# One-core graph network kernel: the attention's mix as two rounded products per tile, target one-hots on ScalarE

## The chip, the cores and the metric

The kernel runs on one core of a Trainium2 chip. The metric is the device time of one execution in microseconds (us); the median of three runs before the change is 1675.29 us. TensorE does the matrix products, VectorE (DVE) and ScalarE (ACT) the elementwise work, GpSimd (POOL) issues the indexed gathers, SyncE (SP) the plain loads and stores. Each engine works through its own instructions in order and waits on semaphores for the others.

## What is computed

Four graph layers on 1250 nodes of 1024 features and 21250 edges that are sorted by target, each added to its input and normalised. The change lies in the second, an attention layer:

```python
xl = (x @ Wl).reshape(n, H, D)          # H = 4 heads, D = 64
xr = (x @ Wr).reshape(n, H, D)
msg = xl[src] + xr[dst]
act = jnp.where(msg > 0, msg, NEG_SLOPE * msg)
e = jnp.einsum('ehd,hd->eh', act, att)
m = jax.ops.segment_max(e, dst, num_segments=n)
p = jnp.exp(e - m[dst])
denom = jax.ops.segment_sum(p, dst, num_segments=n)
alpha = p / (denom[dst] + 1e-16)
out = jax.ops.segment_sum(alpha[..., None] * xl[src], dst, num_segments=n)
```

The last sum, over the edges of each target, is "the mix" here. Its weighted rows `p * xl[src]` are in f32.

## The kernel before

`attention_stage` cuts the nodes into 20 sub-blocks of 63 targets. A sub-block `j` has a window of 1280 edges, ten tiles of 128, which are handled as five pairs; pair `i` is the pair `q = i % 5` of sub-block `j = i // 5`, called q0 to q4. All engines run the same loop over `i`, each with its own list of what it does at which `q`, and that written order is all that sets the order of the work.

For each pair, in turn:

- TensorE, `messages(i)`: turns the gathered rows `got` (L1076) and adds the target's row by a product with the one-hots `hot_t` (L1081), in PSUM. It waits until VectorE has taken the pair two before.
- ScalarE, `scale(i)` (L1176): the slope times the message, into `scaled`.
- VectorE, `bend(i)` (L1234): the larger of message and `scaled`, into `bent`.
- ScalarE, `bend(i)` (L1184): `bent` rounded, into `bent_r`.
- TensorE, `score(i)`, two pairs later: scores of each edge (L1099), and spread over all targets for the maximum (L1093, L1105).
- VectorE, `take_max(i)` (L1240), two pairs later.

For each sub-block, one sub-block behind the pairs, VectorE does `take_best` (L1246 to L1258) and, for a still earlier sub-block, `finish` (L1290 to L1302) in q1, `find_edges` (L1265, the one-hots `hot` by edge) in q2, `clamp` (L1273) and `weigh` of the first five tiles (L1280) in q3, and `weigh` of the other five in q4. In q0 it makes `hot_t` for the next sub-block: `find_nodes` (L1225), one comparison of 1280 targets with the node number of each partition. ScalarE does `exponentials` in q3: `keep` (L1191), and the weights of all ten tiles (L1197) in the last column of `weighted`. TensorE does `take_shift` in q3 (L1117, L1121: the new maximum is taken off the scores), and the mix (L1136) of the sub-block two back: tile 0 in q0, tile 1 in q1, tiles 2 and 3 in q2, tiles 4 to 9 in q3 around the shift. A mix tile is one f32 product: `hot` (126 columns of it) stays in the array and 260 columns of `weighted` stream through; a profile shows it as two records. `weighted` has two buffers of ten tiles.

"Rounded" below is the type F32R, which TensorE streams in one record per product; f32 takes two. SyncE loads the targets `dst_wide` of a later sub-block once `hot_t` of two before is made; GpSimd refills a third of `got` once `weigh` has read it. At the very start TensorE runs filler products (L1145), rounded, 256 columns wide, with 126 columns of weights.

## Time and profile before

| | us |
|---|---|
| median of 3 runs | 1675.29 (1672.97 to 1675.77) |
| profiled execution | 1674.77 |
| its span | 1673.0 |
| TensorE busy in the span | 1516.2 (91%) |
| VectorE busy | 840.0 (50%) |
| ScalarE busy | 437.1 (26%) |
| GpSimd busy | 321.2 (19%) |
| mean granted clock of TensorE | 0.966 of full speed |

The attention stage takes about 350 us of the span, from about 352 to 702 us. The shares above are means over stages with different limits; what counts for this change is who waits for whom in that stage. Busy times come from one profiled execution. Matrix products overlap in the array, so what one costs is read from start to next start, not from its duration; consecutive instructions of VectorE overlap a little as well.

### The profile page before, as it was taken

Reading aid. Unit: us, or ns where it says so; the run is one execution under the profiler, and the core shown is the slowest. Engines: PE = TensorE matmul, PEld = TensorE weight load, DVE = VectorE, ACT = ScalarE, POOL = GpSimd, SP = SyncE. Lnnn points to the kernel's source line nnn. Section 1 sums busy time; section 2 is a strip of 40 time slices with the busy share of each in tenths; the row PEclk is TensorE's granted clock in tenths of the full one; section 3 lists DMA queues with packets and bytes.
Section 4 is the critical chain, followed back from the end, with each engine's and each line's share of the span. In section 5 each row is a group of like instructions: output and inputs, shape, how many; then the busy total and the mean of one; then the engine's idle time right before and its main releaser. Section 6 shows DMA issues by size and latency. Waiting matters only on the chain.

```text
span 1673.0 us, 21286 instructions
## 1 busy us (share of the span) xinstructions
PE 1516.2 (91%) x8273; PEld 1305.9 (78%) x8273; DVE 840.0 (50%) x1264; ACT 437.1 (26%) x757; POOL 321.2 (19%) x321
## 2 busy tenths in 40 slices
PE   0898799959999999766999999999999999999995
PEld 0787688859999999644888877888888888888884
DVE  6897665537888788586133354332111333332222
ACT  3672332223333333244111122121111311211110
POOL 3000000037776666054000000000000010000000
PEclk9997999979999999887999999999999999999998
DMA  0365243344444444265122234224222342333231
GB/s 24 106 175 189 99 131 111 97 141 122 146 129 140 144 127 123 81 234 195 57 108 82 82 111 154 104 92 145 108 82 82 114 167 101 117 120 108 106 111 59
DMA packets 99038, 197.38 MB, mean 118 GB/s; under 512 B 24614, under 2 KB 58686, under 8 KB 98938
## 3 DMA queue, kind: packets, MB, share of 16 engines
q1 hardware_dynamic: 75834, 121.19, 22.2%
q0 software_dynamic: 23104, 74.83, 13.0%
q8 instruction: 66, 1.08, 0.3%
q14 instruction: 34, 0.28, 0.1%
HBM read 142.05 MB, written 53.92 MB: 117 GB/s over the span
## 4 chain that ended last, share of the span: by engine, by line
PE 50%; DVE 3%; DMA 1%; ACT 1%; DVEq 1%; issue 1%; POOL 0%; POOLq 0%; ACTq 0%
PE layers_y_ps L1606 31%; PE layers_sum_ps L1569 17%; PE layers_turn_ps L1588 2%; DMA layers_raw<-in_L_gnn_W_self 1%; DVE layers_y L603 1%; DVEq L1759 1%; ACT layers_w_hi L1654 1%; DVE layers_w_lo L1721 0%; ACT layers_plain L1680 0%; DMA layers_raw<-in_L_gnn_W_up 0%; DMA layers_counts<-counts_d 0%; DVE layers_ln_stats L597 0%; DVEq L598 0%; DVE layers_turned_lo L1729 0%; DVE layers_y L1758 0%
## 5 line engine op out<-in xcount | busy, mean ns | idle before, releaser
L1057 POOL DMA_INDIRECT attention_got<-xl_d,attention_src x200 | 218.5, 1093 | 404.3 <-DMA attention_src<-in_src_held 314.4
L1606 PE MATMUL layers_y_ps<-layers_w_hi,layers_turned_hi 128*128 128x512 f32 x840 | 269.4, 402 | 12.9 <-DVE layers_turned_lo L1729 11.4
L1729 DVE TENSOR_TENSOR layers_turned_lo<-layers_turn_ps,layers_turned_hi 128x1024 fp32r<-128x1024 f32 (+1 forms) x60 | 65.3, 1089 | 426.5 <-ACT layers_turned_hi L1664 426.5
L1606 PE MATMUL layers_y_ps<-layers_w_lo,layers_turned_hi 128*128 128x512 f32 x840 | 262.5, 394 | 0.0
L1606 PE MATMUL layers_y_ps<-layers_w_hi,layers_turned_lo 128*128 128x512 f32 x840 | 261.9, 393 | 0.0
L1569 PE MATMUL layers_sum_ps<-layers_parts_hi,layers_counts 128*128 128x512 f32 x600 | 187.4, 394 | 8.4 <-POOL layers_parts_lo L1516 5.1
L1606 PEld LDWEIGHTS layers_y_ps<-layers_w_hi,layers_turned_hi 128*128 128x128 f32 x840 | 155.6, 192 | 44.0 <-DVE layers_turned_lo L1729 13.3
L1606 PEld LDWEIGHTS layers_y_ps<-layers_w_lo,layers_turned_hi 128*128 128x128 f32 x840 | 160.3, 191 | 34.5
L1569 PE MATMUL layers_sum_ps<-layers_parts_lo,layers_counts 128*128 128x512 f32 x600 | 186.5, 392 | 0.0
L1606 PEld LDWEIGHTS layers_y_ps<-layers_w_hi,layers_turned_lo 128*128 128x128 f32 x840 | 159.9, 190 | 34.0
L1569 PEld LDWEIGHTS layers_sum_ps<-layers_parts_hi,layers_counts 128*128 128x128 f32 x600 | 114.0, 190 | 32.8 <-issue 5.5
L1664 ACT ACTIVATE layers_turned_hi<-layers_turn_ps 128x1024 fp32r<-128x1024 f32 (+1 forms) x60 | 54.9, 915 | 300.7 <-PE layers_turn_ps L1588 300.7
L1569 PEld LDWEIGHTS layers_sum_ps<-layers_parts_lo,layers_counts 128*128 128x128 f32 x600 | 113.9, 190 | 24.0
L1764 DVE TENSOR_TENSOR layers_y<-layers_y_ps,layers_side 128x1024 f32<-128x1024 f32 x50 | 61.2, 1224 | 128.7 <-PE layers_y_ps L1606 126.6
L1099 PEld LDWEIGHTS attention_score_ps<-edges_att_pick,attention_bent 128*128 128x128 f32 x800 | 104.8, 191 | 4.8
L1136 PE MATMUL attention_mix_ps<-attention_weighted,attention_hot 128*126 128x260 f32 x400 | 106.8, 391 | 0.9 <-DVE attention_weighted L1280 0.9
L1184 ACT ACTIVATE attention_bent_r<-attention_bent 128x512 fp32r<-128x512 f32 x100 | 62.7, 627 | 135.2 <-DVE attention_bent L1234 132.2
L1099 PE MATMUL attention_score_ps<-edges_att_pick,attention_bent 128*128 128x4 f32 x800 | 94.9, 242 | 0.0
L1240 DVE TENSOR_REDUCE attention_pair_max<-attention_spread_ps 128x2 f32<-128x512 f32 x100 | 68.2, 682 | 41.7 <-PE attention_spread_ps L1105 41.6
L1234 DVE TENSOR_TENSOR attention_bent<-attention_message_ps,attention_scaled 128x512 f32<-128x512 f32 x100 | 68.2, 682 | 14.0 <-ACT attention_scaled L1176 14.0
L1136 PEld LDWEIGHTS attention_mix_ps<-attention_weighted,attention_hot 128*126 128x126 f32 x400 | 68.1, 188 | 8.1 <-DVE attention_weighted L1280 1.3
L1176 ACT ACTIVATE attention_scaled<-attention_message_ps 128x512 f32<-128x512 f32 x100 | 58.5, 585 | 57.5 <-PE attention_message_ps L1081 57.2
...
## 6 DMA issues: line engine op xcount, KB each, us to landing
...
```

What stands on the lines that cost most here:

```text
L1057: pool.indirect_dma_start(got[s][:, t, :], None, xl_d, bass.IndirectOffsetOnAxis(src[s][:, t:t + 1], 0))\
L1099: nc.tensor.matmul(score_ps[j % 2][:, 2 * q + u, :], bent[c][:, k * PAIR + u * P:k * PAIR + (u + 1) * P], g["att_pick"][:, k, :], start=(q ...
L1136: last = nc.tensor.matmul(mix_ps[j % 2][:, :, :].rearrange("p h d -> p (h d)"), hot[j % 2][:, t:t + 2, :].rearrange("p t n -> p (t n)"), w ...
L1176: nc.scalar.activation(scaled[b][:, :], message_ps[b][:, :, :].rearrange("p k e -> p (k e)"), ACT.Copy, scale=SLOPE).then_inc(scaled_ready, 1)
L1184: nc.scalar.activation(bent_r[c][:, :], bent[c][:, :], ACT.Copy).then_inc(bent_r_ready, 1)
L1234: nc.vector.tensor_tensor(bent[c][:, :], message_ps[b][:, :, :].rearrange("p k e -> p (k e)"), scaled[b][:, :], ALU.max).then_inc(bent_rea ...
L1240: nc.vector.tensor_reduce(pair_max[j % 2][:, q, :], spread_ps[i % 2][:, :, :], AX.X, ALU.max)\
L1569: last = nc.tensor.matmul(sum_ps[:, a:a + HALF], counts[:, k, :], part[:, k, a:a + HALF], start=(i == 0), stop=(i == len(order) - 1))
L1606: last = nc.tensor.matmul(y_ps[n % 2][:, a:a + HALF], rows_in[:, k, :], w[:, begin + k, a:a + HALF], start=(k == 0 and p == 0), stop=(k == ...
L1664: nc.scalar.activation(hi.rearrange("p b n -> p (b n)"), turn_ps[:, 0:width], ACT.Copy)\
L1729: nc.vector.tensor_tensor(lo.rearrange("p b n -> p (b n)"), turn_ps[:, 0:width], hi.rearrange("p b n -> p (b n)").bitcast(F32), ALU.subtract)\
L1764: nc.vector.tensor_tensor(out, product, side[:, :], ALU.add).then_inc(y_ps_free, 1)
```

## The change

The mix becomes two rounded products per tile that add into the same sum: one with the high part of the weighted rows (rounded to F32R), one with the low part (what the rounding left). ScalarE makes the high part by a copy, VectorE the low part by a subtraction. `weighted` becomes one buffer of five tiles, `weighted_hi` and `weighted_lo` one buffer of ten tiles each, and the exponentials of a sub-block come in two pieces, one per half. The one-hots `hot_t` are made by ScalarE: the absolute distance of node and target, and then `relu(1 - distance)`; VectorE's comparison goes. The functions `node_distance`, `weights` and `weighed_part` (of ScalarE and of VectorE) are new.

```diff
-        hot = slots("hot", [P, SUB_TILES + 1, SUB])
-        weighted = slots("weighted", [P, SUB_TILES, HEADS, HEAD_DIM + 1])
+        hot = slots("hot", [P, SUB_TILES + 1, SUB], F32R)
+        weighted_hi = m.sb("weighted_hi", [P, SUB_TILES, HEADS, HEAD_DIM + 1], F32R)
+        weighted_lo = m.sb("weighted_lo", [P, SUB_TILES, HEADS, HEAD_DIM + 1], F32R)
+        weighted = m.sb("weighted", [P, PAIRS_HELD, HEADS, HEAD_DIM + 1])
...
             def mix(j, tiles):
                 for t in tiles:
                     if t % PAIRS_HELD == 0:
-                        pe.wait_ge(weighed, 2 * j + t // PAIRS_HELD + 1)
+                        pe.wait_ge(weighed_low, 2 * j + t // PAIRS_HELD + 1)
...
-                    last = nc.tensor.matmul(mix_ps[j % 2][:, :, :].rearrange("p h d -> p (h d)"),
-                                            hot[j % 2][:, t:t + 2, :].rearrange("p t n -> p (t n)"),
-                                            weighted[j % 2][:, t].rearrange("p h d -> p (h d)"), start=(t == 0),
-                                            stop=(t == SUB_TILES - 1))
+                    for part in (weighted_hi, weighted_lo):
+                        last = nc.tensor.matmul(mix_ps[j % 2][:, :, :].rearrange("p h d -> p (h d)"),
+                                                hot[j % 2][:, t:t + 2, :].rearrange("p t n -> p (t n)"),
+                                                part[:, t].rearrange("p h d -> p (h d)"),
+                                                start=(t == 0 and part is weighted_hi),
+                                                stop=(t == SUB_TILES - 1 and part is weighted_lo))
+                    if t == PAIRS_HELD - 1:
+                        last.then_inc(mixed_half, 1)
...
+            def weights(j, half):
+                tiles = slice(half * PAIRS_HELD, (half + 1) * PAIRS_HELD)
                 act.wait_ge(clamp_ready, j + 1)
-                if j >= 2:
-                    act.wait_ge(mixed_in, j - 1)
-                nc.scalar.activation(weighted[b][:, :, :, HEAD_DIM], clamped[b][:, :, :], ACT.Exp)\
+                if j or half:
+                    act.wait_ge(weighed_low, 2 * j + half)
+                nc.scalar.activation(weighted[:, :, :, HEAD_DIM], clamped[j % 2][:, tiles, :], ACT.Exp)\
                     .then_inc(exp_ready, 1)
+            def weighed_part(j, half):
+                tiles = slice(half * PAIRS_HELD, (half + 1) * PAIRS_HELD)
+                act.wait_ge(weighed, 2 * j + half + 1)
+                if j:
+                    act.wait_ge(mixed_in if half else mixed_half, j)
+                nc.scalar.activation(weighted_hi[:, tiles].rearrange("p t h d -> p (t h d)"),
+                                     weighted[:, :, :, :].rearrange("p t h d -> p (t h d)"), ACT.Copy)\
+                    .then_inc(weighed_high, 1)
+            def node_distance(j):
...
+                nc.scalar.activation(hot_t[s][0:2 * SUB, :].rearrange("p (t e) -> p t e", e=P),
+                                     dst_wide[j % 2][0:2 * SUB, :].rearrange("p (e t) -> p t e", e=P), ACT.Abs,
+                                     bias=g["node"][0:2 * SUB, j:j + 1], scale=-1.0).then_inc(distance_ready, 1)
+            def find_nodes(j):
+                act.wait_ge(distance_ready, j + 1)
+                nc.scalar.activation(hot_t[j % 3][0:2 * SUB, :], hot_t[j % 3][0:2 * SUB, :].bitcast(F32), ACT.Relu,
+                                     bias=g["one"][0:2 * SUB, :], scale=-1.0).then_inc(hot_t_ready, 1)
...
-            for i in range(LAST + PAIRS_HELD):
+            for i in range(LAST + PAIRS_HELD + 2):
                 j, q = i // PAIRS_HELD, i % PAIRS_HELD
                 if i < LAST:
                     scale(i)
-                if q == 3 and j >= 1:
+                if q == 3 and 1 <= j <= SUBS:
                     exponentials(j - 1)
+                    weights(j - 1, 0)
                 if i < LAST:
                     bend(i)
+                if q == 4 and 1 <= j <= SUBS:
+                    weighed_part(j - 1, 0)
+                    weights(j - 1, 1)
+                if q == 0 and 2 <= j <= SUBS + 1:
+                    weighed_part(j - 2, 1)
+                if q == 1 and j + 1 < SUBS:
+                    node_distance(j + 1)
+                if q == 2 and j + 1 < SUBS:
+                    find_nodes(j + 1)
...
+            def weighed_part(j, half):
+                tiles = slice(half * PAIRS_HELD, (half + 1) * PAIRS_HELD)
+                dve.wait_ge(weighed_high, 2 * j + half + 1)
+                nc.vector.tensor_tensor(weighted_lo[:, tiles].rearrange("p t h d -> p (t h d)"),
+                                        weighted[:, :, :, :].rearrange("p t h d -> p (t h d)"),
+                                        weighted_hi[:, tiles].bitcast(F32).rearrange("p t h d -> p (t h d)"),
+                                        ALU.subtract).then_inc(weighed_low, 1)
...
-                if q == 0 and j + 1 < SUBS:
-                    find_nodes(j + 1)
+                if q == 0 and 2 <= j <= SUBS + 1:
+                    weighed_part(j - 2, 1)
...
                 if q == 4 and 1 <= j <= SUBS:
+                    weighed_part(j - 1, 0)
                     weigh(j - 1, 1)
```

On VectorE, from the first `weigh` in q3 to the extra work of the next q0, a sub-block before has (with the numbers of the buffers, and in brackets the semaphores waited for):

```order
L1280 TENSOR_TENSOR attention_weighted0<-attention_got1,attention_weighted0 128x20x64 [waits attention_hot_ready,attention_exp_ready]
L1234 TENSOR_TENSOR attention_bent2<-attention_message_ps1,attention_scaled1 128x512 [waits attention_scored,attention_scaled_ready]
L1240 TENSOR_REDUCE attention_pair_max1<-attention_spread_ps1 128x2 [waits attention_scored]
L1280 TENSOR_TENSOR attention_weighted0<-attention_got1,attention_weighted0 128x20x64 [waits attention_hot_ready,attention_exp_ready]
L1234 TENSOR_TENSOR attention_bent0<-attention_message_ps0,attention_scaled0 128x512 [waits attention_scored,attention_scaled_ready]
L1240 TENSOR_REDUCE attention_pair_max1<-attention_spread_ps0 128x2 [waits attention_scored]
L1225 TENSOR_SCALAR attention_hot_t1<-attention_dst_wide1,edges_node 126x1280 [waits attention_shifted,attention_dst_wide_ready1]
```

and now:

```order
L1317 TENSOR_TENSOR attention_weighted<-attention_got1,attention_weighted 128x20x64 [waits attention_hot_ready,attention_exp_ready]
L1271 TENSOR_TENSOR attention_bent2<-attention_message_ps1,attention_scaled1 128x512 [waits attention_scored,attention_scaled_ready]
L1277 TENSOR_REDUCE attention_pair_max1<-attention_spread_ps1 128x2 [waits attention_scored]
L1326 TENSOR_TENSOR attention_weighted_lo<-attention_weighted,attention_weighted_hi 128x1300 [waits attention_weighed_high]
L1317 TENSOR_TENSOR attention_weighted<-attention_got1,attention_weighted 128x20x64 [waits attention_hot_ready,attention_exp_ready]
L1271 TENSOR_TENSOR attention_bent0<-attention_message_ps0,attention_scaled0 128x512 [waits attention_scored,attention_scaled_ready]
L1277 TENSOR_REDUCE attention_pair_max1<-attention_spread_ps0 128x2 [waits attention_scored]
L1326 TENSOR_TENSOR attention_weighted_lo<-attention_weighted,attention_weighted_hi 128x1300 [waits attention_weighed_high]
```

A subtraction that waits for ScalarE's copy stands ahead of the second `weigh` in q4, and another takes the place of the comparison in q0.

On ScalarE, from `keep` in q3 to the rounding of the next q1, a sub-block before has:

```order
L1191 ACTIVATE attention_keep1<-attention_score_ps1 63x2x2 [waits attention_out_ready,attention_shifted]
L1197 ACTIVATE attention_weighted1<-attention_clamped1 128x40 [waits attention_mixed_in,attention_clamp_ready]
L1184 ACTIVATE attention_bent_r0<-attention_bent0 128x512 [waits attention_scored,attention_bent_ready]
L1176 ACTIVATE attention_scaled0<-attention_message_ps0 128x512 [waits attention_bent_ready,attention_message_ready]
L1184 ACTIVATE attention_bent_r1<-attention_bent1 128x512 [waits attention_scored,attention_bent_ready]
L1176 ACTIVATE attention_scaled1<-attention_message_ps1 128x512 [waits attention_bent_ready,attention_message_ready]
L1184 ACTIVATE attention_bent_r2<-attention_bent2 128x512 [waits attention_scored,attention_bent_ready]
L1176 ACTIVATE attention_scaled0<-attention_message_ps0 128x512 [waits attention_bent_ready,attention_message_ready]
L1184 ACTIVATE attention_bent_r0<-attention_bent0 128x512 [waits attention_scored,attention_bent_ready]
```

and now, from the copy in q4 to the second one-hot instruction in the next q2 (in q3 the order is as before):

```order
L1215 ACTIVATE attention_weighted_hi<-attention_weighted 128x1300 [waits attention_mixed_half,attention_weighed]
L1207 ACTIVATE attention_weighted<-attention_clamped1 128x20 [waits attention_weighed_low,attention_clamp_ready]
L1183 ACTIVATE attention_scaled1<-attention_message_ps1 128x512 [waits attention_bent_ready,attention_message_ready]
L1191 ACTIVATE attention_bent_r0<-attention_bent0 128x512 [waits attention_scored,attention_bent_ready]
L1215 ACTIVATE attention_weighted_hi<-attention_weighted 128x1300 [waits attention_mixed_in,attention_weighed]
L1183 ACTIVATE attention_scaled0<-attention_message_ps0 128x512 [waits attention_bent_ready,attention_message_ready]
L1191 ACTIVATE attention_bent_r1<-attention_bent1 128x512 [waits attention_scored,attention_bent_ready]
L1224 ACTIVATE attention_hot_t1<-attention_dst_wide0,edges_node 126x1280 [waits attention_shifted,attention_dst_wide_ready0]
L1183 ACTIVATE attention_scaled1<-attention_message_ps1 128x512 [waits attention_bent_ready,attention_message_ready]
L1191 ACTIVATE attention_bent_r2<-attention_bent2 128x512 [waits attention_scored,attention_bent_ready]
L1230 ACTIVATE attention_hot_t1<-attention_hot_t1,all_one 126x1280 [waits attention_distance_ready]
```

Four instructions of 1280 or 1300 columns now stand between the rounding of one pair and the `scale` of the next, in q4, q0, q1 and q2; in q4 the second piece of the exponentials stands there too and waits for VectorE's subtraction.

## Rows read from the trace of the kernel before

**Rows 1.** Busy times in one sub-block (first line: columns; x: instructions; PEclk: granted clock).

```profile
core 0: us, PE busy (x) PEld busy (x) DVE busy (x) ACT busy (x) POOL busy (x), PEclk, DMA share, GB/s
482.02:498.10 16.08, 16.08 (x121) 15.08 (x120) 13.23 (x26) 5.98 (x12) 10.95 (x11) 1.00 0.46 136
```

**Rows 2.** Waits in 350:700 us: in total, times, longest.

```profile
DVE attention_pair_max L1240 <- PE attention_spread_ps L1105: 41.6, 20, 2.4
```

**Rows 3.** VectorE in order of time: start, us, what, [idle before <-releaser].

```profile
492.34 0.68 DVE L1234 TENSOR_TENSOR attention_bent<-attention_message_ps,attention_scaled 128x512 f32<-128x512 f32 x1
...
494.85 0.67 DVE L1234 TENSOR_TENSOR attention_bent<-attention_message_ps,attention_scaled 128x512 f32<-128x512 f32 x1
...
498.92 0.68 DVE L1234 TENSOR_TENSOR attention_bent<-attention_message_ps,attention_scaled 128x512 f32<-128x512 f32 x1
...
500.84 0.68 DVE L1234 TENSOR_TENSOR attention_bent<-attention_message_ps,attention_scaled 128x512 f32<-128x512 f32 x1
...
503.81 0.69 DVE L1240 TENSOR_REDUCE attention_pair_max<-attention_spread_ps 128x2 f32<-128x512 f32 x1 [2.19 <-PE attention_spread_ps L1105]
...
505.82 0.68 DVE L1234 TENSOR_TENSOR attention_bent<-attention_message_ps,attention_scaled 128x512 f32<-128x512 f32 x1
...
507.02 1.48 DVE L1280 TENSOR_TENSOR attention_weighted<-attention_got,attention_weighted 128x1280 f32<-128x1280 f32 x1
508.42 0.68 DVE L1234 TENSOR_TENSOR attention_bent<-attention_message_ps,attention_scaled 128x512 f32<-128x512 f32 x1
```

**Rows 4.** TensorE in order of time, filler and mix, each with what follows.

```profile
390.11 0.63 PE L1145 MATMUL attention_mix_ps<-edges_att_wide,edges_mask 128*126 128x256 f32 x4
390.58 0.60 PE L1076 MATMUL attention_message_ps<-all_ident,attention_got 128*128 128x128 f32 x4
...
496.55 1.04 PE L1136 MATMUL attention_mix_ps<-attention_weighted,attention_hot 128*126 128x260 f32 x4
497.43 0.60 PE L1076 MATMUL attention_message_ps<-all_ident,attention_got 128*128 128x128 f32 x4
```

**Rows 5.** Groups of VectorE by line and shape: xcount | busy us, mean ns of one.

```profile
L1280 DVE TENSOR_TENSOR attention_weighted<-attention_got,attention_weighted 128x1280 f32<-128x1280 f32 x40 | 59.3, 1486 | 0.3 <-ACT attention_weighted L1197 0.3
...
L1225 DVE TENSOR_SCALAR attention_hot_t<-attention_dst_wide,edges_node 126x1280 fp32r<-126x1280 int32 x20 | 27.8, 1391 | 0.8 <-DMA attention_dst_wide<-in_dst_held 0.8
L1735 DVE TENSOR_TENSOR layers_parts_lo<-layers_x,layers_parts_hi 128x1024 fp32r<-128x1024 f32 x20 | 24.3, 1215 | 0.0
```

**Rows 6.** Groups of ScalarE by line and shape.

```profile
L1184 ACT ACTIVATE attention_bent_r<-attention_bent 128x512 fp32r<-128x512 f32 x100 | 62.7, 627 | 135.2 <-DVE attention_bent L1234 132.2 <-PE attention_spread_ps L1105 3.0
...
L1667 ACT ACTIVATE layers_parts_hi<-layers_x 128x1024 fp32r<-128x1024 f32 x20 | 21.0, 1051 | 0.0
L1680 ACT ACTIVATE layers_plain<-layers_y,all_root 128x1024 f32<-128x1024 f32 x10 | 11.5, 1150 | 25.6 <-DVE layers_y L603 25.6
...
L1197 ACT ACTIVATE attention_weighted<-attention_clamped 128x40 f32<-128x40 f32 x20 | 5.5, 275 | 10.4 <-DVE attention_clamped L1273 10.4
```

**Rows 7.** ScalarE and VectorE in order of time, hand-offs between them.

```profile
493.06 0.63 ACT L1184 ACTIVATE attention_bent_r<-attention_bent 128x512 fp32r<-128x512 f32 x1 [1.48 <-DVE attention_bent L1234]
493.60 0.58 ACT L1176 ACTIVATE attention_scaled<-attention_message_ps 128x512 f32<-128x512 f32 x1
...
670.47 0.58 ACT L1176 ACTIVATE attention_scaled<-attention_message_ps 128x512 f32<-128x512 f32 x1
...
671.09 0.69 DVE L1234 TENSOR_TENSOR attention_bent<-attention_message_ps,attention_scaled 128x512 f32<-128x512 f32 x1 [0.58 <-ACT attention_scaled L1176]
```

**Rows 8.** TensorE in order of time after a wait in a later stage.

```profile
998.44 0.72 PE L1606 MATMUL layers_y_ps<-layers_w_hi,layers_turned_hi 128*128 128x512 f32 x2 [3.40 <-DVE layers_turned_lo L1729]
```

**Rows 9.** Busy times and granted clock of the stretch that follows (columns as in rows 1).

```profile
998.40:1002.00 3.60, 3.56 (x10) 2.82 (x11) 3.45 (x3) 2.10 (x3) 0.53 (x1) 0.59 0.39 146
```

**Rows 10.** VectorE in order of time at the end of the attention stage.

```profile
682.70 0.68 DVE L1234 TENSOR_TENSOR attention_bent<-attention_message_ps,attention_scaled 128x512 f32<-128x512 f32 x1
...
698.43 0.42 DVE L1302 TENSOR_TENSOR attention_mixed<-heads_summed,attention_inverse 63x256 f32<-63x256 f32 x1
```

33 lines of the change are left out of this document (16 added, 17 removed).

## The prediction

> **What bounds the kernel now.** The chain that ended last names only the later dense layers, so I read the attention stage by itself. It runs from about 352 to 702 us, in 20 sub-blocks of five pairs of edge tiles. The busy times of one whole sub-block in the middle come first [rows 1]: TensorE is busy 16.08 of 16.08 us at granted clock 1.00, VectorE 13.2, ScalarE 6.0. TensorE sets the period. The list of waits agrees: VectorE's large wait is the 41.6 us in 20 pieces at `take_max` for TensorE's scores [rows 2], while ScalarE's is the 132.2 us for VectorE's `bend` (L1184 in [rows 6]). The third view is VectorE in order of time over one sub-block [rows 3]. Call the pairs of a sub-block q0 to q4, and let each step run from one `bend` to the next: q0 2.51 (492.34 to 494.85), q1 4.07, q2 1.92, q3 4.98 and q4 2.60, together 16.08. Of the q3 step 2.19 is the wait for TensorE. Without it VectorE needs 13.9 us, 87% of the period. So TensorE is the bound, but VectorE is close behind, and the change gives VectorE more.
>
> **What the change gives: TensorE.** A mix tile is today one f32 product in two records; four records take 0.88 us (496.55 to 497.43 [rows 4]), so 0.44 per tile. The nearest row for one rounded product with a 126-column weight is the filler: four of 256 columns take 0.47 us (390.11 to 390.58), 0.12 each; by the 0.63 us until the last of them ends it is 0.16 each, the dearer bound. Two products of 260 columns then cost 0.24 to 0.32 per tile; I take 0.24, since the mix runs in a row as the filler does. Ten tiles give back 2.0 us per sub-block (1.2 by the dear end): TensorE needs 14.1 of 16.08.
>
> **VectorE.** Removed: `find_nodes`, 1.39 us busy [rows 5], 1.31 with the 0.08 that it shares with its neighbour. Added: two subtractions of 128x1300. Nearest rows are 128x1024 in the same form, 1.215, and `weigh`, 128x1280, 1.486 [rows 5]: 1.50 us each, 1.42 from start to next start, since a `weigh` of 1.48 is followed by the next `bend` after 1.40 (507.02 to 508.42 [rows 3]), the same 0.08. VectorE's own work becomes 13.9 - 1.31 + 2 x 1.42 = 15.4 us. Even with no wait at all the new bound would be 15.4, not 14.1. `weigh` itself stays two instructions of the same size.
>
> **ScalarE.** Added per sub-block: two copies of 128x1300 (the high part of each half), `node_distance` and the new `find_nodes`, and the exponentials in two pieces. A copy of 512 takes 0.627 and one of 1024 takes 1.051 [rows 6], 0.83 ns per element: 1.28 us for 1300. With a per-partition operand 1024 take 1.150 instead of 1.051, so the two of 1280 cost about 1.35 each. That is 5.3 us more on an engine busy 6.0 of 16.08: by busy time it fits. But ScalarE works in its written order, and that order interlocks with VectorE's: `scale`, then VectorE's `bend`, then ScalarE's rounding `bend`. So I add up each step with its hand-offs.
>
> Fixed offsets, all from a `bend` that starts at 0: ScalarE's rounding starts at 0.72 (492.34 to 493.06), its next instruction can start 0.54 later at 1.26 (493.06 to 493.60 [rows 7]), a hand-off from ScalarE to VectorE takes 0.04 (670.47 + 0.58 to 671.09), and VectorE's `take_max` holds it from 0.60 to 1.20.
>
> - q0, before 2.51: the high copy runs from 1.26 to 2.54, the subtraction starts at 2.58 and holds VectorE until 4.00. VectorE waits 1.38 of this. `find_nodes` is gone from here. New step 4.00.
> - q1, before 4.07: `take_best` and `finish` keep VectorE; `node_distance` (1.26 to 2.61) and the next `scale` are done by 3.1. The cover is 4.07 long, so even a `node_distance` of 2.2 us costs nothing. Step 4.07.
> - q2, before 1.92: the second one-hot instruction runs from 1.26 to 2.61, the next `scale` can start at 2.52 and ends at 3.10, so the next `bend` starts at 3.14. Step 3.14; `find_edges` covers only up to 1.92.
> - q3, before 4.98: the 2.19 us for TensorE go, because TensorE is no longer behind. `clamp` from 0.60, `take_max` from 0.72, `weigh` from 1.32, next `bend` at 2.72. Step 2.72. The `keep` wait is covered: the shift products start some 2.3 us into q1 and are done before q2 is half over.
> - q4, before 2.60: again copy and subtraction, 2.58 to 4.08. The second half's exponentials now share one buffer with the first, so they wait for that subtraction: 4.12 to 4.38 (0.275 for the 40 columns of today [rows 6], slightly less for 20). The second `weigh` starts at 4.42 and holds VectorE until 5.82. Step 5.82. Queued behind the exponentials on ScalarE is the next `scale`; it ends at 4.9, in time.
>
> Sum: 4.00 + 4.07 + 3.14 + 2.72 + 5.82 = 19.75 us against 16.08, **+3.67 per sub-block**. As a cross-check: VectorE's work 15.4 plus four waits of 1.38, 1.22, 1.38 and 0.34 makes 19.7.
>
> TensorE then has about 5.6 us idle per sub-block. The longest piece is at the first mix tile of the next sub-block, which waits for the subtraction of q4: some 3.3 us. The trace shows what such a gap does to the clock: after a wait of 3.40 us the next 3.6 us ran at a granted clock of 0.59, that is mostly at 1.2 GHz [rows 8, 9]. A half-speed stretch of that length costs TensorE 1.7 us; it still has about 2.3 us idle ahead of the shift products and more than 2 us between the shift's end and `keep`. I count zero.
>
> The gather, the loads and the stores: `weighed` still frees the gathered rows twice per sub-block, three slots deep, and GpSimd works 10.9 of 16.08 us [rows 1]; with 19.75 it has more room. SyncE's load of the targets waits for the one-hots, which come two pairs later in a longer sub-block and are used one sub-block after; the cover is a whole period. Zero.
>
> **The sum.** From the first `bend` of sub-block 2 to that of sub-block 19 are 17 periods: +62. The first two carry little of the new work and start bound by the gather: +2.5, between 0 and 5. The last sub-block up to its last `bend`: 13.48 before (16.08 - 2.60), 13.93 after: +0.4. The end, 682.70 to 698.85 [rows 10], is 16.15 long: there the copy and subtraction stand bare three times and the second `weigh` waits for the first subtraction. The last `take_max` moves from 3.2 to 8.6 after that `bend`, the clamp follows 4.3 later instead of 4.7, and from the clamp to the end the chain is weigh 1.5, copy 1.3, subtraction 1.5, exponentials 0.3, weigh 1.5, copy 1.3, subtraction 1.5 and two `finish` of 1.8, with its hand-offs 13.0 against 8.2: +9.8. Together +75. The profiled execution took 1674.77 (span 1673.0), half a microsecond under the median of 1675.29, so about **1749**.
>
> Bounds of the prices: copy 1.24 to 1.40 (just under the slope, or as if it had an operand per partition), subtraction 1.43 to 1.58 (as `weigh`, or 1.215 scaled by the columns), one-hot instruction on the q2 path 1.26 to 1.45. Per sub-block that is -0.3 to +0.5, so 1743 to 1759, and with the start and a little lost clock 1734 to 1768.
>
> The one-hots cost 1.39 us once on VectorE [rows 5] and by the rows of [rows 6] some 2.7 us in two instructions on ScalarE. The Trainium skill, page "ScalarE: Activation LUTs", section "Rules for kernel authors", puts relu, add and their like on VectorE rather than ScalarE, which speaks against this half of the change. By the rows the sum with the one-hots on ScalarE is 1749; had the rule been followed, they would have fitted the 1.38 us wait of q0 and freed q2 of its 1.22, an estimate of 18.5 per sub-block or some 1727.
>
> **Rivals.**
> - *The waits overlap more than I add up.* If the copies came early enough, VectorE's 15.4 us alone would set the period: 20 x 0.68 less than now, about 1662, faster. For it: ScalarE is idle 10 of 16 us. Against: in the written order each copy stands behind the rounding of the same pair, and VectorE's next instruction but one needs it. It decides only if the four waits together fall under 0.7 of 4.3 us. 0.03.
> - *TensorE remains the bound* and all of its 2.0 us shows: 1675 - 40 = 1635. VectorE's 15.4 forbids it. 0.01.
> - *Half of the waits are hidden*, by a ScalarE that overlaps consecutive instructions more than 0.09: period 17.6, about 1706. 0.05.
> - *The clock stays low.* If TensorE ran at half speed for most of a sub-block, say 13 us, it would lose 6.5, of which 4.5 are idle now: +2 each, about 1789. It decides from about 9 us on. Against: one gap in a sub-block. 0.05.
> - *The products are not cheaper*: if rounded ones of 260 columns took as long as the f32 records, 0.22 each, a tile would cost what it does now and TensorE would need 16.1 of 19.75, still covered: +5 at most, near 1754, inside the range. If each took the full 0.44, TensorE would need 20.5 and the time would be near 1770. 0.02.
>
> **How the numbers follow.** Chain as added up 0.84, the rivals as above. Of the 0.84 some 0.8 lies within 1734 to 1768; the rest is left out. Differences under 0.2%, 3.4 us, cannot be told from none. Faster by more: the first two rivals, 0.04. Within: 0.01, from the lower end of the half-hidden waits. Slower: all the rest, 0.84 + 0.04 + 0.05 + 0.02 = 0.95.
>
> **What would show it.** Right: a period near 19.7; VectorE waiting at the subtraction for the copy twice per sub-block, about 1.4 each, and at one `bend` for `scale` about 1.2; no wait at `take_max` for TensorE; TensorE's mix records 0.12 apart and a gap of some 3 us ahead of a mix tile. Wrong: a period under 16.1, a copy far from 1.28, or TensorE without gaps.

## The result and the profile after

| | before | changed | ratio |
|---|---|---|---|
| device time, median (lowest to highest), us | 1675.35 (1672.97 to 1677.09) | 1787.93 (1771.85 to 1797.02) | 1.0665 [1.0634, 1.0697] |
| profiled execution, us | 1674.77 | 1790.23 | |
| its span, us | 1673.0 | 1788.5 | |
| mean granted clock of TensorE over the span | 0.966 | 0.896 | |

The forecast was 1749 in a range of 1734 to 1768. The direction was right, the size was not: the profiled execution lost 115.5 us where 75 were added up.

The page of the changed kernel, span, busy times and the line of the granted clock in forty slices:

```profile
span 1788.5 us, 21466 instructions
## 1 busy us (share of the span) xinstructions
PE 1594.7 (89%) x8273; PEld 1394.3 (78%) x8273; DVE 881.0 (49%) x1284; ACT 560.8 (31%) x857; POOL 319.0 (18%) x321
...
PEclk9997999796666666876889999999999999999998
```

The attention stage now runs from 352 to 815 us; from the tenth to the sixteenth slice, 402 to 715 us, the clock stands at 0.6. A table of four stretches of the middle (TensorE, weight loads, VectorE, ScalarE, GpSimd busy, then granted clock, DMA share and GB/s; columns as in rows 1) shows how that mean comes about:

```profile
490.30:507.30 17.00, 13.81 (x116) 13.40 (x117) 13.33 (x24) 10.39 (x16) 8.53 (x9) 1.00 0.38 113
507.30:534.60 27.30, 27.30 (x126) 26.69 (x125) 17.47 (x29) 14.03 (x20) 13.52 (x12) 0.50 0.30 90
534.60:551.70 17.10, 13.95 (x116) 13.54 (x117) 13.45 (x24) 10.37 (x16) 8.65 (x9) 1.00 0.38 113
551.70:579.00 27.30, 27.30 (x126) 26.71 (x125) 17.45 (x30) 14.23 (x20) 13.60 (x13) 0.50 0.30 91
```

The clock switches between its two levels: some 17 us at 2.4 GHz, in which TensorE is idle for 3.2 us, then 27.3 us at 1.2 GHz, in which it is never idle. Such a cycle is two sub-blocks long, 44.3 us in most cases, and seven sub-blocks run at half speed from end to end. Before, [rows 1] showed 1.00 all through. What happens at the point of the fall is seen on TensorE in order of time:

```profile
501.75 0.95 PE L1102 MATMUL attention_score_ps<-edges_att_pick,attention_bent 128*128 128x4 f32 x8
502.56 0.48 PE L1108 MATMUL attention_spread_ps<-attention_bent_r,edges_att_wide 128*128 128x256 f32 x2
506.23 0.39 PE L1140 MATMUL attention_mix_ps<-attention_weighted_hi,attention_hot 128*126 128x260 f32 x1 [3.19 <-DVE attention_weighted_lo L1326]
...
507.60 1.70 PE L1102 MATMUL attention_score_ps<-edges_att_pick,attention_bent 128*128 128x4 f32 x8
```

TensorE waits 3.19 us for the subtraction ahead of the first mix tile, and 1.1 us after that wait the clock is down: the eight score products take 1.70 us where they took 0.95 before the wait. What the low clock does to the sub-block is seen on VectorE, in q3 of the sub-block at half speed and of the next one, at full speed:

```profile
519.43 0.69 DVE L1271 TENSOR_TENSOR attention_bent<-attention_message_ps,attention_scaled 128x512 f32<-128x512 f32 x1 [1.11 <-ACT attention_scaled L1183]
520.40 0.20 DVE L1310 TENSOR_SCALAR attention_clamped<-attention_score_ps 128x40 f32<-128x40 f32 x1 [0.29 <-ACT attention_keep L1198]
524.29 0.69 DVE L1277 TENSOR_REDUCE attention_pair_max<-attention_spread_ps 128x2 f32<-128x512 f32 x1 [3.69 <-PE attention_spread_ps L1108]
524.90 1.48 DVE L1317 TENSOR_TENSOR attention_weighted<-attention_got,attention_weighted 128x1280 f32<-128x1280 f32 x1
526.30 0.68 DVE L1271 TENSOR_TENSOR attention_bent<-attention_message_ps,attention_scaled 128x512 f32<-128x512 f32 x1
...
543.67 0.69 DVE L1271 TENSOR_TENSOR attention_bent<-attention_message_ps,attention_scaled 128x512 f32<-128x512 f32 x1 [1.11 <-ACT attention_scaled L1183]
544.28 0.19 DVE L1310 TENSOR_SCALAR attention_clamped<-attention_score_ps 128x40 f32<-128x40 f32 x1
544.38 0.68 DVE L1277 TENSOR_REDUCE attention_pair_max<-attention_spread_ps 128x2 f32<-128x512 f32 x1
544.98 1.48 DVE L1317 TENSOR_TENSOR attention_weighted<-attention_got,attention_weighted 128x1280 f32<-128x1280 f32 x1
546.38 0.68 DVE L1271 TENSOR_TENSOR attention_bent<-attention_message_ps,attention_scaled 128x512 f32<-128x512 f32 x1
```

At half speed the step of q3 lasts 6.87 us (519.43 to 526.30), of which 3.69 is the wait for TensorE's scores; at full speed it lasts 2.71, without any wait for TensorE. All other steps are the same in both within 0.1 us. From one `bend` of VectorE to the next, against the forecast:

| step | forecast, us | measured in sub-blocks 5 to 16, us |
|---|---|---|
| q0 | 4.00 | 3.98 to 4.00 |
| q1 | 4.07 | 4.36 to 4.43 |
| q2 | 3.14 | 3.12 to 3.13 |
| q3 | 2.72 | 2.71 at full clock, 6.6 to 7.1 at half, 3.5 in sub-block 12 |
| q4 | 5.82 | 5.84 to 5.85 |
| sub-block | 19.75 | 24.0 to 24.4 and 20.1 by turns, 20.9 in sub-block 12 |

The list of waits in the stage (engine, line, waited for, us in total, times, longest):

```profile
DVE attention_weighted_lo L1326 <- ACT attention_weighted_hi L1215: 41.7, 33, 1.4
DVE attention_bent L1271 <- ACT attention_scaled L1183: 41.1, 30, 8.0
...
DVE attention_pair_max L1277 <- PE attention_spread_ps L1108: 38.3, 18, 3.7
PE attention_mix_ps L1140 <- DVE attention_weighted_lo L1326: 37.4, 14, 3.6
ACT attention_scaled L1183 <- PE attention_message_ps L1084: 35.3, 12, 4.2
```

The first two were forecast: 33 waits of some 1.3 us for the high part, and `bend` at q2 waiting for `scale` (1.11 us there; the 8.0 stands at the stage's start). The other three make a circle. TensorE waits for VectorE's subtraction, its clock falls, and then VectorE and ScalarE wait for TensorE. The 38.3 us stood in [rows 2] with 41.6 and were forecast to vanish; they have vanished from the sub-blocks at full clock and grown in the others.

The prices, by line (count, then busy us and mean ns of one), first VectorE's two of the new mix, then ScalarE's instructions:

```profile
L1326 DVE TENSOR_TENSOR attention_weighted_lo<-attention_weighted,attention_weighted_hi 128x1300 fp32r<-128x1300 f32 x40 | 60.5, 1513 | 41.9 <-ACT attention_weighted_hi L1215 41.7
L1317 DVE TENSOR_TENSOR attention_weighted<-attention_got,attention_weighted 128x1280 f32<-128x1280 f32 x40 | 59.5, 1487 | 7.6 <-ACT attention_weighted L1207 7.6
```

```profile
L1224 ACT ACTIVATE attention_hot_t<-attention_dst_wide,edges_node 126x1280 fp32r<-126x1280 int32 x20 | 52.3, 2616 | 5.5 <-DMA attention_dst_wide<-in_dst_held 5.5
L1215 ACT ACTIVATE attention_weighted_hi<-attention_weighted 128x1300 fp32r<-128x1300 f32 x40 | 50.9, 1272 | 4.7 <-DVE attention_weighted L1317 4.7
L1230 ACT ACTIVATE attention_hot_t<-attention_hot_t,all_one 126x1280 fp32r<-126x1280 f32 x20 | 27.0, 1348 | 0.0
L1207 ACT ACTIVATE attention_weighted<-attention_clamped 128x20 f32<-128x20 f32 x40 | 9.6, 239 | 44.7 <-DVE attention_weighted_lo L1326 32.8 <-DVE attention_clamped L1310 11.9
```

Subtraction 1.51 (1.50 forecast), copy 1.27 (1.28), second one-hot instruction 1.35 (1.35), small exponentials 0.24. Only `node_distance` is far off: 2.62 against 1.35.

### The profile page after: what moved, and what is told of

Same layout as the page of the kernel before. It is cut to its first block, busy times and chain, and to the rows that moved or that the text cites. A ratio compares the mean times of both kernels' runs of the same rounds, so it can differ in the third digit from the quotient of the medians.

```text
span 1788.5 us, 21466 instructions
## 1 busy us (share of the span) xinstructions
PE 1594.7 (89%) x8273; PEld 1394.3 (78%) x8273; DVE 881.0 (49%) x1284; ACT 560.8 (31%) x857; POOL 319.0 (18%) x321
## 4 chain that ended last, share of the span: by engine, by line
PE 47%; DVE 2%; DMA 1%; ACT 1%; DVEq 1%; issue 1%; POOL 0%; POOLq 0%; ACTq 0%
PE layers_y_ps L1651 29%; PE layers_sum_ps L1614 15%; PE layers_turn_ps L1633 2%; DVE layers_y L603 1%; DMA layers_raw<-in_L_gnn_W_self 1%; ACT layers_w_hi L1699 1%; DVEq L1804 1%; DVE layers_w_lo L1766 0%; ACT layers_plain L1725 0%; DMA layers_raw<-in_L_gnn_W_up 0%; DMA layers_counts<-counts_d 0%; DVE layers_ln_stats L597 0%; DVE layers_turned_lo L1774 0%; DVEq L598 0%; ACT layers_ln_rstd L592 0%
## 5 line engine op out<-in xcount | busy, mean ns | idle before, releaser
L1102 PEld LDWEIGHTS attention_score_ps<-edges_att_pick,attention_bent 128*128 128x128 f32 x800 | 146.9, 258 | 6.9
L1102 PE MATMUL attention_score_ps<-edges_att_pick,attention_bent 128*128 128x4 f32 x800 | 130.1, 286 | 0.0
L1140 PE MATMUL attention_mix_ps<-attention_weighted_hi,attention_hot 128*126 128x260 f32 x200 | 74.8, 385 | 37.4 <-DVE attention_weighted_lo L1326 37.4
L1079 PE MATMUL attention_message_ps<-all_ident,attention_got 128*128 128x128 f32 x400 | 82.3, 344 | 6.0 <-ACT attention_hot_t L1230 5.2
L1277 DVE TENSOR_REDUCE attention_pair_max<-attention_spread_ps 128x2 f32<-128x512 f32 x100 | 68.3, 683 | 38.3 <-PE attention_spread_ps L1108 38.3
L1140 PEld LDWEIGHTS attention_mix_ps<-attention_weighted_hi,attention_hot 128*126 128x126 f32 x200 | 51.4, 257 | 40.7 <-DVE attention_weighted_lo L1326 40.4
```

Source lines behind the costliest of these rows:

```text
L1079: nc.tensor.matmul(message_ps[b][:, k, u * P:(u + 1) * P], got[s][:, 2 * q + u, k * P:(k + 1) * P], g["ident"][:, :], is_transpose=True, s ...
L1102: nc.tensor.matmul(score_ps[j % 2][:, 2 * q + u, :], bent[c][:, k * PAIR + u * P:k * PAIR + (u + 1) * P], g["att_pick"][:, k, :], start=(q ...
L1140: last = nc.tensor.matmul(mix_ps[j % 2][:, :, :].rearrange("p h d -> p (h d)"), hot[j % 2][:, t:t + 2, :].rearrange("p t n -> p (t n)"), p ...
L1277: nc.vector.tensor_reduce(pair_max[j % 2][:, q, :], spread_ps[i % 2][:, :, :], AX.X, ALU.max)\
```

## The experiments

The theory after the result: the steps were added up rightly, and the difference to the forecast is the clock, which falls at TensorE's gap and stays low for most of two sub-blocks' work. The rival: something else makes every second sub-block long (the gather, for which GpSimd now waits, or the added work itself), and the clock only follows.

**Each half alone.** The changed kernel with the one-hots back on VectorE:

```diff
         @block.scalar
...
-                if q == 1 and j + 1 < SUBS:
-                    node_distance(j + 1)
-                if q == 2 and j + 1 < SUBS:
-                    find_nodes(j + 1)
 
         @block.vector
...
+                if q == 0 and j + 1 < SUBS:
+                    find_nodes(j + 1)
                 if q == 0 and 2 <= j <= SUBS + 1:
                     weighed_part(j - 2, 1)
```

> The changed kernel with one half undone: the targets' one-hots are made by VectorE in one compare at q0, as before; the mix stays two rounded products. Theory (interlock as the prediction added it up, and the clock on top): where the clock is full, steps of 4.0, 4.07, 1.92, 2.72 and 5.85 us, a sub-block of 18.5 instead of 20.05; the wait for the low part of half 0 still leaves TensorE a gap, and if the clock still falls there, two sub-blocks take 41.5 to 44 us and the time is 1760 to 1785; if it stays at 1.00 the time is near 1727. Rival (the one-hots on ScalarE cost nothing, their instructions lie in idle time): steps and time as in the changed kernel, 1788.

Measured: 1794.64 us, ratio to before 1.0699 [1.0662, 1.0736]. Three sub-blocks of its trace, the first two mostly at full clock, the third at half (columns as above):

```profile
423.96:442.85 18.89, 16.79 (x133) 16.25 (x132) 16.45 (x29) 8.42 (x15) 12.28 (x11) 0.94 0.40 116
442.85:461.49 18.64, 16.22 (x116) 15.57 (x116) 16.34 (x29) 8.31 (x15) 12.27 (x11) 0.88 0.41 117
482.73:507.86 25.13, 25.13 (x115) 24.62 (x115) 16.64 (x29) 8.54 (x15) 12.28 (x11) 0.50 0.29 88
```

The interlock came out as expected: steps of 3.99, 4.19, 1.92, 2.70 and 5.84, 18.64 against 18.5. But sub-blocks that run wholly at half clock take 25.1, and the time is 10 us above the expected band and not under that of the full change: there the rival's number came nearer, although its steps did not come. Taking 1.4 us out of the sub-blocks at full clock did not shorten the kernel, since in those at half clock TensorE alone sets the time (25.13 of 25.13 busy).

The kernel before with ScalarE's one-hots alone, the mix as it was:

```diff
         @block.scalar
...
+                if q == 1 and j + 1 < SUBS:
+                    node_distance(j + 1)
+                if q == 2 and j + 1 < SUBS:
+                    find_nodes(j + 1)
 
         @block.vector
...
-                if q == 0 and j + 1 < SUBS:
-                    find_nodes(j + 1)
```

> The kernel before with the other half alone: the one-hots made by ScalarE in two instructions at q1 and q2, the mix as one f32 product per tile as before. Theory: TensorE stays the bound (16.05 us per sub-block at clock 1.00); by the steps VectorE and ScalarE need 1.2 + 4.4 + 3.14 + 2.72 + 2.6 = 14.1 us, so the 1.2 us at q2 and the 0.3 at q1 come out of VectorE's wait for TensorE at q3: 1675, within 5. Rival (the move itself is what costs): 1.2 to 1.5 us in each of 20 sub-blocks, 1699 to 1705.

Measured: 1672.91 us, ratio 0.9983 [0.9967, 0.9999]. VectorE in q2 and q3 of one sub-block:

```profile
500.74 0.69 DVE L1246 TENSOR_TENSOR attention_bent<-attention_message_ps,attention_scaled 128x512 f32<-128x512 f32 x1 [1.05 <-ACT attention_scaled L1176]
...
502.86 0.69 DVE L1252 TENSOR_REDUCE attention_pair_max<-attention_spread_ps 128x2 f32<-128x512 f32 x1 [1.32 <-PE attention_spread_ps L1105]
```

The new wait of 1.05 us for `scale` is there, and the wait for TensorE at q3 has shrunk from 2.19 [rows 3] to 1.32 (its step from 4.98 to 4.12); sub-blocks still take 16.08. This half costs nothing that can be told from none. All of the loss belongs to the mix.

**The wait that the interlock makes.** The changed kernel with two buffers of weighed rows, both exponentials in q3, and each copy ahead of the rounding of its pair:

```diff
-        weighted = m.sb("weighted", [P, PAIRS_HELD, HEADS, HEAD_DIM + 1])
+        weighted = slots("weighted", [P, PAIRS_HELD, HEADS, HEAD_DIM + 1])
...
                     weights(j - 1, 0)
-                if i < LAST:
-                    bend(i)
+                    weights(j - 1, 1)
                 if q == 4 and 1 <= j <= SUBS:
                     weighed_part(j - 1, 0)
-                    weights(j - 1, 1)
                 if q == 0 and 2 <= j <= SUBS + 1:
                     weighed_part(j - 2, 1)
+                if i < LAST:
+                    bend(i)
```

> The changed kernel with its hand-offs moved: the weighed rows have two buffers, so that the second half's exponentials and multiplication do not wait for the first half's subtraction, both exponentials stand in q3, and ScalarE makes each high copy ahead of its rounding of that pair instead of behind it. The same instructions otherwise. Theory: the copy is done 1.3 us into its step, so VectorE subtracts without a wait: steps of 2.8, 4.4, 3.14, 2.72 and 4.2 us, 17.2 in all, 2.8 less than at full clock now; the first mix tile waits some 1.3 us less for its low part, and if that gap of 1.9 us no longer lets the clock fall, the time is 1755 - 18 x 2.8 = 1705, with the shorter end near 1700; if it still falls, 1740 to 1765. Rival (the waits between the two engines are not what makes the sub-block long): 1780 to 1790.

Measured: 1762.74 us, ratio 1.0523 [1.0505, 1.0540]. At full clock the steps are 2.87, 4.38, 3.12, 2.71 and 4.27, 17.36 against 17.2. But TensorE still waits 2.38 us ahead of the first mix tile, and the clock falls during that wait:

```profile
593.65 0.58 PE L1140 MATMUL attention_mix_ps<-attention_weighted_hi,attention_hot 128*126 128x260 f32 x1 [2.38 <-DVE attention_weighted_lo L1326]
```

The sub-block behind it takes 25.0 us. The time lies in the band for a clock that still falls. That was one of the two cases expected; it left open whether the clock or the work makes the long sub-blocks.

**The gap filled.** Now TensorE gets more work instead of less: products whose result is overwritten, ahead of the wait at the first mix tile, in a bank that is about to be started, whose own wait (`out_ready`) moves ahead of them. First 16 in the kernel with early copies:

```diff
+                    if t == 0 and j >= 2:
+                        pe.wait_ge(out_ready, j - 1)
+                    if t == 0:
+                        fill(16, j % 2)
                     if t % PAIRS_HELD == 0:
                         pe.wait_ge(weighed_low, 2 * j + t // PAIRS_HELD + 1)
-                    if t == 0 and j >= 2:
-                        pe.wait_ge(out_ready, j - 1)
```

> The kernel with two buffers and early copies, with 16 fillers (1.9 us) ahead of the first mix tile, where its trace has gaps of 2.4 us at full clock just ahead of each fall of the clock, and 1.0 to 1.4 where it did not fall. Theory: the clock stays at 1.00, every sub-block takes the 17.36 that this kernel's sub-blocks at full clock take, and the time is 1675 + 17 x 1.3 + some 8 at the end = 1705 (1698 to 1712). Rival (its long sub-blocks have another cause): 1745 to 1765.

Measured: 1707.38 us, ratio 1.0189 [1.0169, 1.0210]. One sub-block:

```profile
464.74:482.10 17.36, 16.52 (x137) 15.85 (x136) 15.16 (x28) 11.97 (x17) 10.83 (x11) 1.00 0.42 126
```

Ten sub-blocks in a row take 17.34 to 17.38 at clock 1.00, and the time is 55 us under that of the same kernel without fillers (1762.74). The clock fell once more, in sub-block 12, and sub-blocks 12 and 13 took 18.28 and 20.00. Added work on TensorE took 55 us away, and the mean granted clock of the profiled execution rose from 0.909 to 0.957. The rival falls.

The same was done to the changed kernel itself, in three forms. With 24 fillers at the first mix tile alone:

> The changed kernel, with 24 filler products of 256 columns (0.117 us each at full clock, 2.8 us together) put on TensorE ahead of its wait for the first mix tile of every sub-block, where the changed kernel's trace has a gap of 3.1 to 3.3 us in every second sub-block. Nothing else is moved, no wait is taken away. Theory (the gap lets the clock fall, and the half-speed stretch of some 27 us that follows makes TensorE the bound of the next sub-block): the granted clock stays at 1.00 through the middle of the stage, the long sub-blocks of 24.2 us become 20.0 to 20.5 like their neighbours, the 3.7 us waits at the take_max of q3 go, and the time is near 1755 (1750 to 1765). Rival (the long sub-blocks come from something else, as the gather, for which GpSimd now waits 131 us in 16 pieces, and the clock falls because TensorE starves): periods still alternate and the time is 1785 to 1795, or more, since the fillers are extra work.

Measured: 1783.56 us, ratio 1.0648 [1.0623, 1.0673]: the time of the theory was missed, and it lies just under the rival's band. The mean clock rose from 0.896 to 0.926 and the stretches at full clock grew from 17 to between 27 and 44 us, but the clock still fell. Ahead of one fall (at 530.9) TensorE had idled at two other places:

```profile
529.29 0.63 PE L1079 MATMUL attention_message_ps<-all_ident,attention_got 128*128 128x128 f32 x4 [1.24 <-DVE attention_bent L1273]
...
530.62 0.60 PE L1120 MATMUL attention_score_ps<-attention_shift,attention_hot_t 128*128 128x4 f32 x3 [0.47 <-DVEq L1295]
```

And while the clock is low, 24 fillers take twice as long and stand in the way of the messages: the step of q0 rose from 3.99 to between 5.5 and 6.6 there. In the second form 12 more stood at q3, in the other mix bank:

```diff
+                if q == 3 and 2 <= j < SUBS:
+                    if j >= 3:
+                        pe.wait_ge(out_ready, j - 2)
+                    fill(9, (j - 1) % 2)
                 if i < LAST:
                     messages(i)
+                if q == 3 and 2 <= j < SUBS:
+                    fill(3, (j - 1) % 2)
```

> The changed kernel with fillers in all its gaps: the 24 ahead of the first mix tile as in the run with one gap filled, and 9 more ahead of the messages of q3 and 3 ahead of the shift products, where that run's trace, at full clock, still shows gaps of 1.24 and 0.47 us just ahead of the point at which its clock fell. Theory (idle TensorE lets the clock fall, and the half-speed stretch makes the long sub-blocks): granted clock 1.00 through the middle of the stage, every sub-block 20.0 to 20.4, time 1755 (1750 to 1765). Rival (fillers only shift the waiting, and the changed kernel's time does not hang on the clock): 1780 or more.

Measured: 1846.92 us, ratio 1.1010 [1.0988, 1.1032]. That bank is not free when TensorE gets there:

```profile
PE attention_mix_ps L1154 <- DVE attention_mixed L1355: 63.1, 17, 4.7
```

The wait for VectorE's `finish` was a new one, 17 times and 63.1 us; this run says nothing on the clock. The third form puts 14 fillers at q3 and writes them to columns of the open bank that the mix doesn't use, so that nothing new is waited for:

```diff
+            def fill_beside(n, b):
+                for _ in range(n):
+                    nc.tensor.matmul(mix_bank[b][:, KH * PAIR - 240:], g["mask"][:, 0:2 * SUB],
+                                     g["att_wide"][:, :, :].rearrange("p k e -> p (k e)")[:, 0:240],
+                                     start=False, stop=False, skip_group_check=True)
...
+                if q == 3 and 2 <= j < SUBS:
+                    fill_beside(10, j % 2)
                 if i < LAST:
                     messages(i)
+                if q == 3 and 2 <= j < SUBS:
+                    fill_beside(4, j % 2)
```

> The changed kernel with its gaps filled, and no new wait: 24 fillers ahead of the first mix tile, and 10 ahead of the messages of q3 and 4 ahead of the shift products, these 14 written to columns of the open mix bank that the mix doesn't use. (In the run that filled both gaps before, those 12 stood behind a wait for the other mix bank, and TensorE waited up to 4.7 us for VectorE's finish; that run said nothing on the clock.) Theory (the clock is the whole difference between forecast and result): clock 1.00 in the middle, sub-blocks of 20.05, 1755 (1748 to 1765). Rival (fillers also cost, or the clock falls all the same): 1775 or more.

Measured: 1753.07 us, ratio 1.0460 [1.0441, 1.0479]. Two sub-blocks in a row:

```profile
503.07:523.17 20.10, 19.21 (x159) 18.40 (x159) 15.25 (x27) 12.14 (x17) 11.03 (x11) 1.00 0.36 108
523.17:543.27 20.10, 19.21 (x159) 18.41 (x159) 15.25 (x27) 12.14 (x17) 11.03 (x11) 1.00 0.37 109
```

From sub-block 2 on every sub-block takes 20.07 to 20.11 us at clock 1.00, with steps of 3.99, 4.41, 3.12, 2.71 and 5.85. This is the changed kernel without the fall of the clock, and its time is 4 us from the forecast. (Its profiled execution was the longest of four, 1759.38; there sub-block 2 starts 5 us later than in the changed kernel.)

**What makes `node_distance` long.** The regrouping of the targets is moved from the first one-hot instruction to the second:

```diff
-                nc.scalar.activation(hot_t[s][0:2 * SUB, :].rearrange("p (t e) -> p t e", e=P),
-                                     dst_wide[j % 2][0:2 * SUB, :].rearrange("p (e t) -> p t e", e=P), ACT.Abs,
+                nc.scalar.activation(distance[0:2 * SUB, :], dst_wide[j % 2][0:2 * SUB, :], ACT.Abs,
...
-                nc.scalar.activation(hot_t[j % 3][0:2 * SUB, :], hot_t[j % 3][0:2 * SUB, :].bitcast(F32), ACT.Relu,
+                nc.scalar.activation(hot_t[j % 3][0:2 * SUB, :].rearrange("p (t e) -> p t e", e=P),
+                                     distance[0:2 * SUB, :].rearrange("p (e t) -> p t e", e=P), ACT.Relu,
```

> The changed kernel with the regrouping of the targets moved from the first one-hot instruction to the second: the distance is read as it lies (int32) and written to a buffer of its own in f32, and the second instruction reads that f32 with the stride of ten elements. It tells what makes node_distance take 2.62 us where 1.35 was predicted. If the stride does: distance 1.35, second 2.6, and the step of q2 grows from 3.12 to some 4.4. If the int32 does: distance 2.6, second 1.35, steps as in the changed kernel. If it takes both: 1.35 and 1.35, the step of q1 4.1. The time itself decides nothing here.

Measured, ScalarE's groups by line:

```profile
L1230 ACT ACTIVATE attention_hot_t<-attention_distance,all_one 126x1280 fp32r<-126x1280 f32 x20 | 52.3, 2617 | 0.0
...
L1225 ACT ACTIVATE attention_distance<-attention_dst_wide,edges_node 126x1280 f32<-126x1280 int32 x20 | 27.0, 1348 | 5.8 <-DMA attention_dst_wide<-in_dst_held 5.8
```

The stride of ten elements makes the 2.62, in int32 and in f32 alike; int32 read as it lies takes 1.35. The time, 1801.99 us (two runs, ratio 1.0744 [1.0723, 1.0765]), is longer than the changed kernel's; the long instruction now stands at q2, whose step takes 4.4 instead of 3.12, and sub-blocks at full clock take 21.1.

**A version that uses the change where it pays.** The kernel before, one-hots on VectorE, and two rounded products for the last tiles only, which TensorE multiplies some three pairs after their rows are weighed; the copy on ScalarE and the subtraction on VectorE stand once per sub-block, at q0 (the cut is from the run with four tiles, where `SPLIT_FROM` is 6):

```diff
-                                            weighted[j % 2][:, t].rearrange("p h d -> p (h d)"), start=(t == 0),
+                    if t < SPLIT_FROM:
+                        parts = [(ones.bitcast(F32), weighted[j % 2][:, t])]
+                    else:
+                        parts = [(ones, part[:, t - SPLIT_FROM]) for part in (weighted_hi, weighted_lo)]
...
+                if q == 0 and 2 <= j <= SUBS + 1:
+                    weighed_part(j - 2)
```

With the last five tiles:

> The kernel before with only half of the change's mix: tiles 0 to 4 stay one f32 product each, tiles 5 to 9 become two rounded products, with one copy on ScalarE and one subtraction on VectorE at q0, behind the one-hots that VectorE keeps. The products of tiles 5 to 9 come three pairs later, so nothing waits for the subtraction at once. Theory: TensorE needs 16.08 - 1.0 = 15.1 us, VectorE 13.9 + 1.42 = 15.3, steps 4.0, 4.1, 1.92, 2.72 and 2.6 = 15.4; TensorE idles too little for its clock to fall; 17 periods of 0.65 less and some 3 more at the end: 1667 (1660 to 1672). Rival (two rounded products cost what one f32 product does, or VectorE and ScalarE wait for each other here too): 1675 to 1690.

Measured: 1678.44 us in the median of 12 runs, of which eleven took 1667.86 to 1680.82 and one 1694.44; the ratio, 0.9993 [0.9975, 1.0011], is without that one. The time missed the theory's band and lies in the rival's. The period is 15.60, as expected within 0.2 us, and VectorE's steps set it; but in the profiled execution the clock was low from 436.9 to 450.5 us, and sub-blocks 4 and 5 took 18.33 and 18.76: 5.9 us lost. Over the twelve runs the mean clock goes from 0.963 in the shortest to 0.946 in the longest. With four and with three tiles:

> The kernel before with the two rounded products for tiles 6 to 9 alone, otherwise as in the run with five. There VectorE set a period of 15.60, TensorE idled some 0.3 us in each, and the clock fell once, which cost 6 us. Now TensorE needs 16.08 - 0.8 = 15.3 (estimate), VectorE's steps are 3.7, 4.2, 1.92, 2.72 and 2.6 = 15.1. Theory: TensorE is the bound again and never idles, so the clock stays at 1.00; period 15.3 to 15.45, some 2.5 us more at the end: 1665 (1661 to 1670). Rival (this small idle time isn't what let the clock fall there): a fall as before, 1670 to 1678.

> The same with tiles 7 to 9 alone. TensorE needs 16.08 - 0.6 = 15.5, VectorE's steps are 3.4, 4.2, 1.92, 2.72 and 2.6 = 14.8. Theory: period 15.5, no idle time on TensorE, clock 1.00, 2 us more at the end: 1668 (1664 to 1672). Rival: as for four tiles, 1670 to 1678.

Measured: four tiles 1669.80 us, ratio 0.9964 [0.9950, 0.9977]; three tiles 1670.52 us, ratio 0.9965 [0.9954, 0.9976]. A sub-block with four:

```profile
491.79:507.25 15.46, 15.46 (x121) 14.59 (x120) 14.51 (x27) 6.84 (x13) 11.20 (x11) 1.00 0.45 142
```

TensorE is the bound again and never idle, the clock stays at 1.00 from sub-block 1 on, and both periods are 15.48 instead of 16.08. These are the two versions that beat the kernel before, by some 5 us (0.35%). That the fourth tile shortens nothing further is seen on TensorE; the kernel before, last three tiles and what follows them, then the run with four tiles:

```profile
500.84 1.58 PE L1136 MATMUL attention_mix_ps<-attention_weighted,attention_hot 128*126 128x260 f32 x6
502.06 0.58 PE L1093 MATMUL attention_spread_ps<-attention_hot_t,edges_mask 128*128 128x512 f32 x1
502.48 0.95 PE L1099 MATMUL attention_score_ps<-edges_att_pick,attention_bent 128*128 128x4 f32 x8
```

```profile
498.97 0.47 PE L1147 MATMUL attention_mix_ps<-attention_weighted_hi,attention_hot 128*126 128x260 f32 x1
499.28 0.28 PE L1147 MATMUL attention_mix_ps<-attention_weighted_lo,attention_hot 128*126 128x260 f32 x1
499.39 0.61 PE L1120 MATMUL attention_score_ps<-attention_shift,attention_hot_t 128*128 128x4 f32 x5
...
500.26 0.39 PE L1147 MATMUL attention_mix_ps<-attention_weighted_hi,attention_hot 128*126 128x260 f32 x1
...
501.08 0.39 PE L1096 MATMUL attention_spread_ps<-attention_hot_t,edges_mask 128*128 128x512 f32 x1
501.31 0.95 PE L1102 MATMUL attention_score_ps<-edges_att_pick,attention_bent 128*128 128x4 f32 x8
```

The last three tiles take 0.82 us from start to start instead of 1.22, and the product behind them, which no longer follows an f32 mix product, 0.23 instead of 0.42: together the 0.6 of the period. The fourth tile (498.97) stands right behind f32 products; its first product takes 0.31 and its pair 0.42, as much as an f32 tile.

## Why the prediction missed

*What bounds the kernel, and what the change gives TensorE.* Right. TensorE set the period and the move frees it. In the changed kernel at full clock two mix tiles in a row take 0.48 us (537.64 to 538.12) where they took 0.88, the forecast 0.24 per tile; the run with four tiles shows a place where that price did not hold, right behind f32 products. (VectorE's 13.9 of 16.08 us are 86%, not 87.)

*The prices.* Subtraction, copy, second one-hot instruction and exponentials within 0.03 us. `node_distance` was mis-sized: 1.35 forecast, 2.62 measured. The prediction said that up to 2.2 would be covered in q1, and the rest shows: q1 takes 4.41 instead of 4.07, 0.34 per sub-block. VectorE's compare reads the same targets with the same stride in 1.39 us [rows 5], so that row gave no sign of it. The Trainium skill, page "SBUF — State Buffer", section "Door 1: The DMA port swizzle", says that accesses within one 16-byte line of the memory run at full speed and that each one to a new line pays extra; ScalarE's two rows agree, 2.62 against 1.35, and VectorE's 1.39 with the same stride does not, so for VectorE the measurement decides.

*The interlock, step by step.* Right for the steps at full clock: 3.99, 4.41, 3.12, 2.71 and 5.85 with the clock held by fillers. 20.09 against 19.75, and all of the difference is the term above.

*The sum.* Between the first `bend` of sub-blocks 2 and 19 the forecast had +62, the run with the clock held has +67.3 (341.5 against 274.2), the changed kernel +99.7 (373.9). The start was +2.5 as forecast (397.47 against 394.97), the last sub-block +1.9 instead of +0.4, the end +12.1 instead of +9.8 (28.3 against 16.15). So of the 41 us by which the profiled execution exceeds the forecast, some 32 are the clock (373.9 less 341.5), 5 are `node_distance`, and 4 stand at the last sub-block and the end.

*The clock: this is the step that failed.* The prediction found the gap at the right place with the right size (3.3 us forecast, 3.1 to 3.3 measured in five sub-blocks, 1.4 to 2.8 in the others that have one) and said that a half-speed stretch behind it would last 3.6 us, after the one in [rows 8, 9], cost TensorE 1.7 and be absorbed: "I count zero". The runs showed a stretch of 27.3 us per two sub-blocks in its place, with which no time is left to absorb anything; it cost 32 us. What failed is the length: where the stretch was short, absorption came out about as the prediction has it ("It decides from about 9 us on": 6.8 us at half speed from 749.7 left sub-block 18 at 20.05 us, 10.2 us from 729.2 made sub-block 17 21.25). One stretch of a dense layer was carried over to a stage with other products and other waits; why the clock came back so soon there, and in some sub-blocks here, and so late in most, no run shows. Within those 27.3 us TensorE is the bound and all its idle time is used up. The rival "the clock stays low" was worked out at +2 per sub-block for 13 us at half speed, 1789; measured are 13.65 us per sub-block on average and 1787.93. Its mechanism was right, and its price of 2 us too: 32 us over 17 periods are 1.9. That the time itself came within 1 us is partly luck, as 9 us of the excess are not the clock. Its chance of 0.05 was too low, and the argument against it ("one gap in a sub-block") had no row behind it. The range left it out.

The Trainium skill, page "TensorE: Matmul & The Clock Gate", section "HAM oscillation — how this bites in real kernels", describes a kernel whose TensorE waits in each of its tiles and pays for a fall of the clock each time. The changed kernel's trace agrees as to the falls: the clock falls in nearly every second sub-block. It does not agree as to their length: the section puts the low clock at some 1.67 us for each tile, here it lasted 27.3 us in five of the seven long stretches, and the measurement decides.

*The other rivals.* No overlap beyond the added-up one was seen; TensorE as the bound at full speed did not come back, only at half. The products were cheaper, 0.12 apart in a row. The Trainium skill's rule that the prediction cites, one-hots on VectorE, was forecast to be worth 1.2 us per sub-block at full clock: 1.4 were measured there, but the kernel as a whole gained nothing by it, and in the kernel before the move to ScalarE cost nothing.
